# Out projection of heads 4 to 27 by seven block products on pairs of heads, with the weight's forms made in the first stage

### Which function is being tuned?

```python
# x (8,128,512), ctx (8,128,512), H = 32 heads, DH = 128
def _L0_xattn_ref(hidden_states, key_value_states, attention_mask, position_bias, ln_weight, w_q, w_k, w_v, w_out):
    x = _rmsnorm(hidden_states, ln_weight)
    h_q = (x @ w_q.T).reshape(b, lq, H, DH)
    h_k = (key_value_states @ w_k.T).reshape(b, lk, H, DH)
    h_v = (key_value_states @ w_v.T).reshape(b, lk, H, DH)
    score = jnp.einsum('bqhd,bkhd->bhqk', h_q, h_k) + position_bias[None]
    score = softmax(where(mask, score, -inf)); score = where(mask, score, 0)
    attn = jnp.einsum('bhqk,bkhd->bqhd', score, h_v).reshape(b, lq, H * DH)
    out = attn @ w_out.T                       # (1024 x 4096) @ (4096 x 512)
    return hidden_states + out
x = x + tanh(g_xattn) * _L0_xattn_ref(layernorm(x), ctx, ...)
x = x + tanh(g_ffn) * _L0_ffn_ref(layernorm(x), W_base, b_base, W_gate, A, B)   # top 2 of 8 experts
```

### Which lines change?

The out projection of heads 4 to 27 (turns 2 to 7) is done by seven block products instead of eight, turned: the weights are the stationary operand, the attention the moving one, and the result stands as outputs by tokens. A turn of four heads is two pairs; within a pair the two heads are the two blocks of the contraction, the two halves of the 512 outputs and the two halves of the 1024 tokens the other blocks. A turn is 14 units, each with 2 pairs of 3 matmuls of 128x512. VectorE adds each unit to one block of `acc_seven`; in the last turn but one 32 transposes turn the sum back and VectorE adds it to `acc`. The seven forms of the attention (three blocks, four sums, each `hi` and `lo`) are made in the second stage by ScalarE, VectorE and GpSimd. The seven forms of `w_o` are made in six groups of the first stage by VectorE and ScalarE, stored to HBM (42 stores of 512 KB) and loaded again in a ring of three. Heads 0 to 3 and 28 to 31 stay as they were, with their weights split in the second stage; `w_base` and `w_b` are split in heads 30 and 31.

```diff
 TURNS = (2, 2, 4, 4, 4, 4, 4, 4, 2, 2)
+BY_SEVEN = range(2, 8)
+PAIRS = 2
+FIRST_BY_SEVEN = 4
+OUT_ORDER = (S_P1, S_P6, S_P7, S_P4, S_P2, S_P5, S_P3)
+UNITS = 2 * STEPS
+C11, C12, C21, C22 = range(4)
+OUT_TO = {S_P1: (C11, 1), S_P6: (C12, 1), S_P7: (C22, -1), S_P4: (C21, -1), S_P2: (C11, 1), S_P5: (C22, -1),
+          S_P3: (C12, 1)}
+BLOCK_STEPS = (S_P1, S_P2, S_P3)
+SUM_STEPS = (S_P5, S_P6, S_P4, S_P7)
+FORM_PLACES = 16
+W_RING = 3
+W_TURNS = {1: 0, 2: 1, 3: 2, 8: 3, 9: 4, 10: 5}
 TURN_OF = [n for n, size in enumerate(TURNS) for _ in range(size)]
 FIRST_OF = [sum(TURNS[:n]) for n in range(len(TURNS))]
 LAST_TURN = len(TURNS) - 1
 LAST = H - 1
-MOST = max(TURNS)
+STANDARD = [h for h in range(H) if TURN_OF[h] not in BY_SEVEN]
...
+def work_behind(n):
+    if n == 0:
+        return []
+    if n - 1 in BY_SEVEN:
+        return [("unit", n - 1, u) for u in range(UNITS)]
+    if n == LAST_TURN:
+        return [(kind, n - 1, t) for t in range(B) for kind in ("tile", "back")]
+    return [("tile", n - 1, t) for t in range(B)]
...
+def done_with(n):
+    return 1 + max(COUNT[item] for item in work_behind(n + 1) if item[0] != "back")
+def form_table():
+    place, free = {}, {}
+    freed_at = {k: done_with(0) if k < 4 else 0 for k in range(FORM_PLACES)}
+    for n in BY_SEVEN:
+        for pair in range(PAIRS):
+            for steps in ((S_P1, S_P5), (S_P2, S_P3, S_P6, S_P4, S_P7)):
+                for i in steps:
+                    k = min(freed_at, key=lambda j: (freed_at[j], j))
+                    place[n, pair, i], free[n, pair, i] = k, freed_at[k]
+                    freed_at[k] = COUNT["unit", n, 2 * OUT_ORDER.index(i) + 1] + 1
+    return place, free
+FORM_AT, FORM_FREE = form_table()
...
         v_scr = nc.dram_tensor("v_scr", (H // 4, P, B, 4 * P), F32).ap()
+        wo_scr = nc.dram_tensor("wo_scr", (len(BY_SEVEN), STEPS, P, 2, BANK), F32).ap()
...
-            attn_hi = [[s2(f"attn_hi{p}_{j}", [P, T], F32R) for j in range(MOST)] for p in range(2)]
-            attn_lo = [[s2(f"attn_lo{p}_{j}", [P, T], F32R) for j in range(MOST)] for p in range(2)]
-            wo_hi = [[s2(f"wo_hi{p}_{j}", [P, D], F32R) for j in range(MOST)] for p in range(2)]
-            wo_lo = [[s2(f"wo_lo{p}_{j}", [P, D], F32R) for j in range(MOST)] for p in range(2)]
-            wbase_lo = s2("wbase_lo", [P, C, D], F32R)
+            forms = s2("forms", [P, FORM_PLACES, T], F32R)
+            attn_std = s2("attn_std", [P, 4, T], F32R)
+            w_ring = [s2(f"w_ring{i}", [P, 2, BANK]) for i in range(W_RING)]
+            wo_std = [s2(f"wo_std{j}", [P, 2, BANK], F32R) for j in range(2)]
+            kept_b12, kept_s1 = s2("kept_b12", [P, BANK]), s2("kept_s1", [P, BANK])
             kT = [s2(f"kT{p}", [P, T]) for p in range(2)]
             qT = [s2(f"qT{p}", [P, T]) for p in range(2)]
             pos_bias = [s2(f"pos_bias{p}", [P, P]) for p in range(2)]
-            b_base_sb = s2("b_base_sb", [P, D])
+            kept_s2 = s2("kept_s2", [P, BANK])
             s2("room0", [P, P * 2])
...
         t_from = [t_raw[B11], t_raw[B21], t_sum[0], t_sum[1], t_raw[B12], t_raw[B21], t_raw[B22]]
-        split = []
-        for h in range(H):
...
+        def form_place(n, pair, i):
+            both = forms[:, FORM_AT[n, pair, i], :]
+            return both[:, 0:BANK], both[:, BANK:2 * BANK]
...
+        def work_at(h):
+            n = TURN_OF[h]
+            work, j = work_behind(n), h - FIRST_OF[n]
+            mine = work[len(work) * j // TURNS[n]:len(work) * (j + 1) // TURNS[n]]
+            return mine[:(len(mine) + 1) // 2], mine[(len(mine) + 1) // 2:]
...
+            def load_wo(m):
+                if m in (0, 3):
+                    for i in range(STEPS):
+                        sp.wait_ge(t_lo_made[i], (0 if i == S_P1 else 1) + m // 3)
+                else:
+                    sp.wait_ge(form_lo_made, STEPS * m)
+                first_head = FIRST_BY_SEVEN + 2 * PAIRS * m
+                if m == 0:
+                    sp.wait_ge(first_t_lo, 2)
+                for r in range(2):
+                    for c in range(2):
+                        src = w_o[first_head + c:first_head + c + 2 * PAIRS - 1:2, :, r * D // 2:(r + 1) * D // 2]
+                        sp.dma_start(wo_block[2 * r + c].rearrange("p (q n) -> p q n", q=PAIRS),
+                                     src.rearrange("q p n -> p q n")).then_inc(wo_loaded, 16)
+            def store_wo(m, steps):
+                for i in steps:
+                    n = STEPS * m + i
+                    sp.wait_ge(form_lo_made, n + 1)
+                    sp.dma_start(wo_scr[m, i, :, :, :], wo_out[n % W_RING][:, :, :]).then_inc(
+                        wo_stored[n % W_RING], 16)
+            def load_form(n, i):
+                k = w_index(n, i)
+                if k >= W_RING:
+                    before = (k - W_RING) // STEPS + BY_SEVEN[0], 2 * ((k - W_RING) % STEPS) + 1
+                    sp.wait_ge(out_projected, COUNT[("unit",) + before] + 1)
+                else:
+                    sp.wait_ge(out_projected, done_with(0))
+                if k == 0:
+                    for s in wo_stored:
+                        sp.wait_ge(s, 16 * STEPS * len(BY_SEVEN) // W_RING)
+                sp.dma_start(w_ring[k % W_RING][:, :, :], wo_scr[n - BY_SEVEN[0], i, :, :, :]).then_inc(
+                    form_loaded[k % W_RING], 16)
...
+            def sum_lo(h, i):
+                n, pair, count, _ = of_pair(h)
+                hi, lo = form_place(n, pair, i)
+                pool.wait_ge(sum_hi_made, of_sum(count, i))
+                pool.tensor_tensor(lo, kept_from[i][:, :], hi.bitcast(F32), ALU.subtract).then_inc(sum_lo_made, 1)
...
+            def wo_hi(m, steps):
+                for i in steps:
+                    n = STEPS * m + i
+                    if i in (S_P1, S_P2, S_P4):
+                        act.wait_ge(wo_loaded, 64 * (m + 1))
+                    else:
+                        act.wait_ge(form_summed, 4 * m + (S_P5, S_P6, S_P7, S_P3).index(i) + 1)
+                    if n >= W_RING:
+                        act.wait_ge(wo_stored[n % W_RING], 16 * (n // W_RING))
+                    act.activation(wo_out[n % W_RING][:, 0, :].bitcast(F32R), wo_from[i], ACT.Copy).then_inc(
+                        form_hi_made, 1)
...
+            def block_hi(h, half, i):
+                n, pair, _, _ = of_pair(h)
+                act.wait_ge(attn_made, 2 * h + half + 1)
+                act.wait_ge(out_projected, FORM_FREE[n, pair, i])
+                act.activation(form_place(n, pair, i)[0], attended[half][:, :], ACT.Copy).then_inc(block_hi_made, 1)
+            def keep_b12(h):
+                _, _, count, _ = of_pair(h)
+                act.wait_ge(attn_made, 2 * h + 2)
+                if count > 0:
+                    act.wait_ge(sum_lo_made, of_sum(count - 1, S_P7))
+                act.activation(kept_b12[:, :], attended[1][:, :], ACT.Copy).then_inc(b12_kept, 1)
+            def sum_hi(h, i):
+                n, pair, count, _ = of_pair(h)
+                act.wait_ge(sums_made, of_sum(count, i))
+                act.wait_ge(out_projected, FORM_FREE[n, pair, i])
+                act.activation(form_place(n, pair, i)[0], kept_from[i][:, :], ACT.Copy).then_inc(sum_hi_made, 1)
...
+            def wo_sum(m, k):
+                if k == 0:
+                    dve.wait_ge(wo_loaded, 64 * (m + 1))
+                    to, a, b = wo_s5, wo_block[A21], wo_block[A22]
+                elif k == 1:
+                    dve.wait_ge(form_summed, 4 * m + 1)
+                    to, a, b = wo_s6, wo_block[A11], wo_s5
+                elif k == 2:
+                    to, a, b = wo_block[A21], wo_block[A11], wo_block[A21]
+                else:
+                    dve.wait_ge(form_summed, 4 * m + 2)
+                    dve.wait_ge(form_lo_made, STEPS * m + 2)
+                    to, a, b = wo_block[A12], wo_block[A12], wo_s6
+                dve.tensor_tensor(to, a, b, ALU.add).then_inc(form_summed, 1)
+            def wo_lo(m, steps):
+                for i in steps:
+                    n = STEPS * m + i
+                    dve.wait_ge(form_hi_made, n + 1)
+                    out = wo_out[n % W_RING]
+                    dve.tensor_tensor(out[:, 1, :].bitcast(F32R), wo_from[i], out[:, 0, :],
+                                      ALU.subtract).then_inc(form_lo_made, 1)
...
@@ -1068,7 +1335,15 @@
                 ln_stage(g)
                 next_lo(g, S_P1)
                 next_lo(g, S_P2)
+                if g in W_TURNS:
+                    for k in range(3):
+                        wo_sum(W_TURNS[g], k)
+                    wo_lo(W_TURNS[g], (S_P1, S_P2))
+                    wo_sum(W_TURNS[g], 3)
+                    wo_lo(W_TURNS[g], (S_P5,))
                 if g == X_FIRST - 1:
+                    for i in (1, 2):
...
+            def block_lo(h, half, i):
+                n, pair, count, _ = of_pair(h)
+                hi, lo = form_place(n, pair, i)
```

(166 more changed lines are left out.)

208 lines of the change are left out of this document (148 added, 60 removed).

### What did one profiled run look like?

One profiled execution on the slowest core, in us unless ns is written; L12 is line 12 of the kernel. 1 busy time (PEld: TensorE's weight loads), 2 busy tenths in 40 slices (PEclk: granted clock), 3 DMA queues, 4 the chain that ended last, 5 costly groups with the idle time before them and its releaser, 6 DMA issues.

```text
span 836.4 us, 12926 instructions
## 1 busy us (share of the span) xinstructions
PE 827.2 (99%) x4338; PEld 699.5 (84%) x4338; DVE 428.6 (51%) x1170; ACT 427.0 (51%) x1043; POOL 419.7 (50%) x301
## 2 busy tenths in 40 slices
PE   9999999999999999999999999999999999999997
PEld 7788888888888888888888989888888888888876
DVE  6975443424443494334243567654545544444674
ACT  4745353635444563434333767766565566544332
POOL 0285537162534445361613566755555555653365
PEclk9999999999999999999999999999999999999999
DMA  6445864636364535536149698765555565630011
GB/s 251 156 173 186 292 221 133 227 124 215 139 214 144 195 117 192 189 115 238 75 171 308 234 357 264 234 195 195 196 183 183 190 197 191 211 120 26 2 38 64
DMA packets 93186, 149.64 MB, mean 179 GB/s; under 512 B 7360, under 2 KB 44352, under 8 KB 93120
## 3 DMA queue, kind: packets, MB, share of 16 engines
q1 hardware_dynamic: 93120, 148.81, 51.9%
HBM read 96.36 MB, written 52.43 MB: 178 GB/s over the span
## 4 chain that ended last, share of the span: by engine, by line
PE 92%; DVE 3%; POOL 2%; issue 1%; DMA 1%; ACT 1%; POOLq 0%; DVEq 0%
PE chain L1273 10%; PE chain L1275 10%; PE chain L1274 10%; PE extra L1273 8%; PE extra L1275 7%; PE extra L1274 7%; PE extra L1461 6%; PE extra L1467 6%; PE extra L1464 6%; PE chain L1422 6%; PE chain L1447 6%; PE extra L1434 3%; DMA wo_raw<-in_w_o 1%; PE chain L1315 1%; PE extra L1319 1%
## 5 line engine op out<-in xcount | busy, mean ns | idle before, releaser
L532 POOL TENSOR_TENSOR w_lo<-w_raw,w_hi 128x1024 fp32r<-128x1024 f32 x33 | 82.0, 2487 | 195.6 <-ACT w_hi L658 195.6
L767 ACT ACTIVATE probs<-probs,neg_max 128x128 f32<-128x128 f32 x256 | 99.3, 390 | 26.2 <-DVE neg_max L1099 26.2
L1461 PE MATMUL extra<-wo_hi,attn_hi 128*128 128x512 f32 x240 | 104.3, 435 | 0.9 <-DVE acc L1126 0.9
L560 POOL TENSOR_TENSOR full_bias<-mask_bias,pos_bias 128x1024 f32<-128x1024 f32 x32 | 76.5, 2391 | 57.1 <-DVE neg_max L1099 43.2
L1467 PE MATMUL extra<-wo_hi,attn_lo 128*128 128x512 f32 x240 | 101.3, 422 | 0.0
L658 ACT ACTIVATE w_hi<-w_raw 128x1024 fp32r<-128x1024 f32 x59 | 62.3, 1058 | 76.1 <-PE extra L1275 65.5
L1464 PE MATMUL extra<-wo_lo,attn_hi 128*128 128x512 f32 x240 | 100.8, 420 | 0.0
L1273 PE MATMUL chain<-t_hi,w_hi 128*128 128x512 f32 x256 | 100.0, 391 | 0.0
L1275 PE MATMUL chain<-t_hi,w_lo 128*128 128x512 f32 x256 | 99.6, 389 | 0.0
L1274 PE MATMUL chain<-t_lo,w_hi 128*128 128x512 f32 x256 | 99.6, 389 | 0.0
L568 POOL TENSOR_TENSOR probs<-probs,prob_scale 128x512 f32<-128x512 f32 x64 | 66.7, 1042 | 61.9 <-DVE prob_scale L1110 60.7
(11 more groups left out here) (186 smaller groups left out, 1801.4 us busy)
## 6 DMA issues: line engine op xcount, KB each, us to landing
kT<-k_scr SPq DMA_DIRECT2D x32, 512.0 KB, 3.6
qT<-q_scr SPq DMA_DIRECT2D x32, 512.0 KB, 4.5
v<-v_scr SPq DMA_DIRECT2D x32, 512.0 KB, 4.3
v_scr<-dve_out SPq DMA_DIRECT2D x48, 256.0 KB, 3.5
k_scr<-dve_out SPq DMA_DIRECT2D x48, 256.0 KB, 2.2
q_scr<-dve_out SPq DMA_DIRECT2D x48, 256.0 KB, 2.0
w_raw<-in_w_k SPq DMA_DIRECT2D x16, 512.0 KB, 4.1
w_raw<-in_w_q SPq DMA_DIRECT2D x16, 512.0 KB, 4.3
```

The source lines that it names most:

```text
L532: pool.tensor_tensor(w_lo[i][:, :], w_from[i][:, :], w_hi[i][:, :].bitcast(F32), ALU.subtract).then_inc(w_lo_made[i], 1)
L560: pool.tensor_tensor(full_bias[:, :, :], mask_bias[:, :, :], pos_bias[p][:, :].unsqueeze(1).broadcast_to([P, B, P]), ALU.subtract).then_in ...
L767: ins = act.activation(probs[p][:, b, :], probs[p][:, b, :], ACT.Exp, bias=neg_max[:, p, b:b + 1], scale=-1.0, accum_out=sums[:, p, b:b + 1])
L1461: pe.matmul(bank, ah[:, at], wh, start=first, stop=False, skip_group_check=True)
```

### How long did it take before?

| what | value |
|---|---|
| time, median of 3 runs | 840.06 us (839.95 to 840.5) |
| profiled execution, its own time and its span | 838.19 us, 836.4 us |
| TensorE busy, share of the span | 827.2 us, 99% |
| VectorE, ScalarE, GpSimd busy | 428.6, 427.0, 419.7 us |
| granted TensorE clock | 1.0 |
| chain that ended last, by engine | TensorE 92%, VectorE 3%, GpSimd 2%, others 1% each |
| HBM read, written | 96.36 MB, 52.43 MB |

### What happened to the run time?

Slower: a run takes 11.3% more time than it did.

The changed kernel takes 934.37 us (median of 4 runs, 933.91 to 935.23) against 840.0 us before on the same chips: 1.1126 times as long, 95% interval 1.1107 to 1.1145. The forecast was 831 us.

The account below looks back on a forecast made before the run. TensorE was taken to bound the kernel at full granted clock. From 840.0 us, 16.6 saved and 3.7 added gave 827.2; 2 us of waits in heads 4 to 7 and small first-stage and evacuation costs led to 831, range 826 to 842.

Parts of the forecast that it names:

- The saving on TensorE: Out projection of heads 4 to 27: 504 matmuls instead of 576 at 0.23 us each, taking away 16.6 us.
- The transposes that turn the sum back: On TensorE, 32 transposes that turn the out projection's sum back add 3.7 us.
- off the path if it fits: Per head, VectorE, ScalarE and GpSimd work 7.0, 6.6 and 7.1 us of 9.3, about 75%, off the path if fitting.
- The longer evacuation of the attention's banks: In the attention, evacuating its banks takes longer and may cost as little as the first stage's 1 or 2 us.
- For heads 4 to 7: Heads 4 to 7: only 7.3 us of matmuls each, filled by GpSimd's 7.1 us; 2 us of waits put there.
- The first stage was put at 1 or 2 us: Six first-stage groups: 7.6 us more VectorE work each fits beside 45% busy; delayed evictions may cost 1 or 2 us.
- the rival that the forecast named as the strongest: Both stages: VectorE's in-order queue stalls TensorE 0.6 us a head, 1 to 2 a group; near 845 us; slower 0.11.
- The chance of 0.85 for faster: Whole kernel: chance 0.85 that the change makes it faster, beside 0.04 for within 0.2% and 0.11 for slower.

### Why was the prediction wrong?

The forecast was 831 us in a range of 826 to 842; the kernel took 934.37. The main cause of the loss: the helpers' new work and the new transfers put waits between TensorE's matmuls, through engines that work their queues in order and through one transfer queue, which shares of busy time don't show. 64.0 us were lost in the walk over the heads, 31.7 us in the first stage (95.7 between the two profiled executions). The 64.0 us have two causes, the attention's four sums of blocks for each pair of heads and the order of the loads of w_o's forms: with the sums and the repeated loads both left out, the heads took 306.3 us instead of 368.1. The 31.7 us are the making of w_o's forms: with five of six turns of them left out, 30.6 us came back.

**The saving on TensorE was right in the middle.** 504 matmuls for 576, at a step of 0.23 us, were to save 16.6 us and take a head from 10.0 to 9.3 us, four heads to 37.2. With the attention's sums left out and the weights' loads moved ahead, four heads in the middle take 37.3 us (40.0 before), and from head 8's attention to head 28's 13.8 us are saved (203.0 to 189.2), as five turns should. Of the last turn's share, 2.8 us, almost nothing shows: in heads 28 and 29, where it is projected, TensorE twice waits 0.9 us for VectorE's add of a unit. All the heads take 300.7 us (304.1 before).

**The transposes that turn the sum back were sized too low.** They were put at 3.7 us. In that same kernel the last two heads take 24.2 us where they took 15.5: 8.7 us more, 4 of them idle, three of these in waits for VectorE's adds out of the two banks.

**The step that failed: the helpers' new work "off the path if it fits".** It compared 7.0, 6.6 and 7.1 us of work of VectorE, ScalarE and GpSimd for each head with the 9.3 us that a head should last, found about 75%, and put 2 us of waits in heads 4 to 7 and none in the others. The engines stood at only 56 to 62% in the middle of the kernel after, and TensorE was still idle for 54.4 us of the heads. The four sums of a pair of heads pass from ScalarE to VectorE, back to ScalarE, to GpSimd, and the next pair's copy on ScalarE waits for that last rest; in each queue the softmax of later heads stands between or behind. With w_o's loads moved ahead of k's and q's, the heads take 343.6 us with the sums and 300.7 without: 42.9 us for the sums, even with a second set of the tiles in which a block and its sums are kept until they are rounded. That second set, for four of the twelve pairs, gave 10.2 us, from 358.4 to 348.2, where the weights were loaded once. Leaving the sums out takes away their work and their waits together, and no run kept the work and took all the waits away; that the waits, not the amount of work, cost most is argued from the engines' 56 to 62%.

The Trainium skill, in Perfetto Trace Analysis, section Optimization Strategy, says that the same gap repeating on the engine that should be saturated can mean too few buffers for the next tile. By that rule, the runs agree in part: the second set took ScalarE's waits for its tile from 31.6 to 8.1 us, and left most of the idle time (46 us of the heads with one set, 36 with two).

**The longer evacuation of the attention's banks, put at 1 or 2 us, was too low.** A block sum reads the bank of the attention, and the next attention matmul waits for it: 6.7 us in two waits of the changed kernel, and 15.3 us with the weights loaded once, when the other wait no longer comes first.

**For heads 4 to 7 the place was right and the size wrong.** They carry few matmuls (about 7.3 us each), and 2 us of waits were forecast. From the second half of head 3's attention to that of head 7's the kernel took 38.6 us where it took 29.0 before: 9.6 more. Without the sums it took 29.0 again.

**The weights' transfers were not in the sum at all.** The forecast looked at the transfers' share, 0.78 in a stretch that had lost only 0.9 us. The share was no limit: with all loads made, at 0.75 and 250 GB/s, TensorE never waited for them. Their order was. In the changed kernel a form's load stands behind the queue's wait for the scores and behind the 1 MB of k and q that are needed four heads on, and lands 6.3 us after its issue, too late. In the kernel without the sums, moving these loads ahead took the heads from 358.2 to 300.7 us; how much of that is the wait for the scores and how much the 1 MB was not tried. The Trainium skill, in DMA: Bandwidth & Descriptors, section Queues, rings and completion order, says that each DMA engine takes the descriptors of a ring in their order. The trace agrees: without the sums the forms landed 6.5 us from issue behind k and q and 4.7 us ahead of them, while k and q went from 3.6 and 4.5 us to 4.1 and 5.3.

**The two causes hid each other.** With the repeated loads of w_o's forms left out the heads take 358.4 us, with the sums left out 358.2, with both left out 306.3. TensorE waits for whichever comes last, so the two don't add up: 10 us each alone, 62 together. No share of the 62 us can be given to either by itself.

**The first stage was put at 1 or 2 us and lost 31.7.** The forecast added 7.6 us of VectorE's work to each of six groups, beside 45% busy, and found that it fits; that left out that this work waits for transfers. With the forms of one turn only, made in group 8, the attention starts at 475.3 us instead of 505.9 (474.2 before). The forms of w_o are made in groups 1 to 3 and 8 to 10 of the first stage's twelve. Of the 31.7 us 29.0 are lost before the transposes of x, in groups 1 to 3, of which two load the first x tiles: 23.2 us idle between 40 and 145 us, and a granted clock of 0.85 between 75 and 145 us. Groups 8 and 9 do the same work and lose nothing. In the longest of these waits, 13.9 us, the chain leads through the x tiles' loads, issued behind w_o's, to VectorE's statistics, w_o's sums and ScalarE's eviction. Moving the layer norm's statistics out of the way gave 5.0 us at the end of the stage; the chain then passed through w_o's load of 7.5 us and a form's store of 6.6 us, for which VectorE and ScalarE stand ahead of their evictions. Whether those transfers alone are the cause was not tried.

**Idle time was paid for more than once.** Over 560 to 570 us, which hold a gap of 4.5 us, TensorE's granted clock is 0.68, between its levels of 1.2 and 2.4 GHz; behind the wait of 13.9 us it is 0.50, the lower level, and a 128x512 matmul steps at 0.43 us where it takes 0.23 at the higher one. Over the heads the clock was 0.94. Compared with the kernel without the sums and with w_o's loads moved ahead, whose heads took 300.7 us, 47.6 us of the 67.4 were idle time (54.4 against 6.8) and 19.5 us more busy time (313.6 against 294.2) for the same matmuls. No price for a lower clock was in the sum, nor in the rival that the forecast named as the strongest: that VectorE's long queue in order, with first-stage sums waiting for transfers and block sums ahead of the softmax, stalls TensorE. That is the right mechanism for the sums and the first stage, but it was put at 0.6 us a head, 1 or 2 us a group and 845 us in all. The chance of 0.85 for faster rested on a test that can't see waits.

What stays open: how much of the sums' cost is work and how much order, which of w_o's transfers holds the first stage, and why the heads took 382.0 us, 13.9 more, in the kernel whose first stage made one turn's forms only.

### What carries over to other kernels?

Where engines feed each other, don't ask whether their work fits into the time, but write down the round trip of a buffer: from the matmul that fills it, through each queue with what stands ahead in it, to the matmul that needs it back; compare that with the time TensorE has other work. Place a new transfer in its queue by when it is needed, not behind a prefetch with heads to spare. And when taking away a suspected cause gives back little, take it away together with the next one before calling it innocent: here two causes worth 10 us each when taken away alone gave 62 us together.

### What did the runs show of the hardware?

In the kernels without the sums, moving 512 KB loads ahead of 1 MB of others in the same queue cut their time from issue to landing from 6.5 to 4.7 us, while the traffic went up from 216 to 265 GB/s (600 to 780 us). Beside 47.6 us more of gaps in the heads, the same matmuls were busy 19.5 us longer (granted clock 0.94 against 0.99), a loss of 67.4 us.
